# Attention row maxima turned by VectorE in 32x32 blocks instead of by TensorE, in a macaron block on eight cores

## The edit

The row maxima are padded to 32 columns and turned by VectorE in four blocks of 32x32, one unit after the pair's last maxima, straight into `m_turned`. The turns by TensorE, their places in the ring of shifted banks and ScalarE's copies are gone. TensorE's order in a unit is now shifted half 0, score half 1, score half 0, shifted half 1, in every unit; before it was so only in units with a turn. `turn_o` comes one unit earlier and ahead of the half-block weighted sums.

```diff
-TURN = 6
+FLIP = 4
-PV_AT, O_OUT, TURN_O = (5, 7, 9, 11), 12, 14
+PV_AT, O_OUT, TURN_O = (5, 7, 9, 11), 12, 13
...
-        m_stage = sb("m_stage", [P, 2, 2 * PARTS * T], F32R)
-        m_turned = sb("m_turned", [2 * PARTS * T, 2, P])
+        m_stage = sb("m_stage", [P, 2, BLOCK], F32R)
+        m_turned = sb("m_turned", [BLOCK, 2, P])
...
-        ring, place = [], {}
-        for k in range(UNITS + LEAD):
-            v, ago = divmod(k - TURN, UNITS_OF_PAIR)
-            if ago == 0 and 0 <= v < LAST_PAIR:
-                ring.append(("max", v))
-            if k >= LEAD:
-                ring += [("scores", k - LEAD, s) for s in range(2)]
...
+        ring = [(u, s) for u in range(UNITS) for s in range(2)]
...
 # SyncE, load_max
-                if v < LAST_PAIR:
-                    e.wait_ge(bank_used, place["max", v] + 1)
-                else:
-                    e.wait_ge(last_max_out, 1)
+                e.wait_ge(m_flipped, v + 1)
...
 # ScalarE
-            def max_out(n, v):
-
-                if v >= 2:
-                    e.wait_ge(m_in[v - 2], M_IN)
-                e.wait_ge(bank_filled, n + 1)
-                e.activation(m_turned[:, v % 2, :], ring_bank(n)[0:2 * PARTS * T, 0:P], ACT.Copy).then_inc(bank_used, 1)
...
 # VectorE
+            def flip_max(v):
+
+                e.wait_ge(m_low, v + 1)
+                if v >= 2:
+                    e.wait_ge(m_in[v - 2], M_IN)
+                for n in range(P // BLOCK):
+                    rows = slice(n * BLOCK, (n + 1) * BLOCK)
+                    i = e.transpose(m_turned[:, v % 2, rows], m_stage[rows, v % 2, :].bitcast(F32))
+                i.then_inc(m_flipped, 1)
...
                 if kind == "unit":
                     reduce_scores(index)
+                    v, after = divmod(index - FLIP, UNITS_OF_PAIR)
+                    if v >= 0 and after == 0:
+                        flip_max(v)
...
-            e.wait_ge(last_max_turned, 1)
-            e.wait_ge(m_in[LAST_PAIR - 2], M_IN)
-            e.tensor_copy(m_turned[:, LAST_PAIR % 2, :], s_pair[0][0:2 * PARTS * T, 1, 0:P]).then_inc(last_max_out, 1)
+            flip_max(LAST_PAIR)
...
 # TensorE
-            def turn_max(v):
-
-                n = place["max", v]
-                ring_free(n)
-                e.wait_ge(m_low, v + 1)
-                e.transpose(ring_bank(n)[0:2 * PARTS * T, 0:P], m_stage[:, v % 2, :].bitcast(F32), ident[:, :])\
-                    .then_inc(bank_filled, 1)
...
             for k in range(UNITS):
                 u = k - LEAD
-                v, ago = divmod(k - TURN, UNITS_OF_PAIR)
-                apart = ago == 0 and v >= 0
-                if apart:
-                    turn_max(v)
                 if u >= 0:
                     shifted(u, 0)
-                    if not apart:
-                        shifted(u, 1)
-                score(k, (1, 0) if apart else (0, 1))
-                if u >= 0 and apart:
+                    score(k, (1, 0))
                     shifted(u, 1)
+                else:
+                    score(k)
                 between(k)
+                g, rest = divmod(u - TURN_O, UNITS_OF_GROUP)
+                if g >= 0 and rest == 0:
+                    turn_o_between(g)
                 g, at = divmod(u - PV_AT[0], UNITS_OF_GROUP)
                 for n, step in enumerate(PV_AT):
                     if g >= 0 and at + PV_AT[0] in (step, step + 1):
                         weighted(g, n, at + PV_AT[0] - step, 2)
-                g, rest = divmod(u - TURN_O, UNITS_OF_GROUP)
-                if g >= 0 and rest == 0:
-                    turn_o_between(g)
...
-            e.transpose(s_pair[0][0:2 * PARTS * T, 1, 0:P], m_stage[:, LAST_PAIR % 2, :].bitcast(F32), ident[:, :])\
-                .then_inc(last_max_turned, 1)
```

More of the change, by code:

```diff
@@ L49, in build @@
     ROWS_IN = 16 * 2 * TERMS
+    BLOCK = 32
     M_IN = 16
@@ L167, in build @@
         s_ps, s_used = sem("s_ps"), sem("s_used")
-        last_max_turned, last_max_out = sem("last_max_turned"), sem("last_max_out")
-        m_high, m_low = sem("m_high"), sem("m_low")
+        m_high, m_low, m_flipped = sem("m_high"), sem("m_low"), sem("m_flipped")
         bank_filled, bank_used, pv_done = sem("bank_filled"), sem("bank_used"), sem("pv_done")
@@ L177, in pair_of, with place @@
             return v, v // PAIRS, v % PAIRS, u % UNITS_OF_PAIR
-        ring, place = [], {}
-        for k in range(UNITS + LEAD):
-            v, ago = divmod(k - TURN, UNITS_OF_PAIR)
-            if ago == 0 and 0 <= v < LAST_PAIR:
-                ring.append(("max", v))
-            if k >= LEAD:
-                ring += [("scores", k - LEAD, s) for s in range(2)]
-        for n, what in enumerate(ring):
-            place[what] = n
+        ring = [(u, s) for u in range(UNITS) for s in range(2)]
+        def place(u, s):
+            return 2 * u + s
         taken, score_place = [], {}
@@ L201, in score_bank @@
             return s_pair[n % 2]
-        drain = place["scores", UNITS - LEAD, 0]
+        drain = place(UNITS - LEAD, 0)
         drain_banks = [st_bank[(drain + n) % ST_BANKS] for n in range(ST_BANKS)] + [s_pair[1][:, s, :] for s in range(2)]
@@ L245, in load_max @@
                 g, hh = divmod(v, PAIRS)
-                if v < LAST_PAIR:
-                    e.wait_ge(bank_used, place["max", v] + 1)
-                else:
-                    e.wait_ge(last_max_out, 1)
+                e.wait_ge(m_flipped, v + 1)
                 e.dma_start(q_rows[MAX_ROWS, g, hh, :].bitcast(F32).rearrange("r (j l) -> r j l", l=P),
-                            m_turned[:, v % 2, :]).then_inc(m_in[v], 16)
+                            m_turned[0:2 * PARTS * T, v % 2, :]).then_inc(m_in[v], 16)
             load_x(A)
@@ L355, in split_max @@
                 if v >= 2:
-                    e.wait_ge(bank_filled, place["max", v - 2] + 1)
-                stage = m_stage[:, v % 2, :].rearrange("p (s t j) -> p s t j", s=2, t=PARTS)
+                    e.wait_ge(m_flipped, v - 1)
+                stage = m_stage[:, v % 2, 0:2 * PARTS * T].rearrange("p (s t j) -> p s t j", s=2, t=PARTS)
                 e.tensor_copy(stage[:, :, 0, :], row_max[:, v % 2, :, :]).then_inc(m_high, 1)
@@ L491, in o_out @@
                 e.activation(o_sb[:, :], shared[:, :], ACT.Copy).then_inc(o_out_done, 1)
[L493 to L501, removed]
+            parts_high(B, att[B].k_ps, k_parts, bk_c, att[B].k_hi, st_bank[1])
+            whole_out(B, 1, st_bank[1])
+            whole_out(B, 2, shared)
+            for n, (u, s) in enumerate(ring):
                 exponential(n, u, s)
@@ L836, in shifted @@
                     e.wait_ge(m_in[v], M_IN)
-                n = place["scores", u, s]
+                n = place(u, s)
                 ring_free(n)
@@ L851, in weighted @@
                         e.wait_ge(o_out_done, g)
-                e.wait_ge(bank_used, place["scores", UNITS_OF_GROUP * g + UNITS_OF_PAIR + kt, 1] + 1)
+                e.wait_ge(bank_used, place(UNITS_OF_GROUP * g + UNITS_OF_PAIR + kt, 1) + 1)
                 cols = slice(half * L // halves, (half + 1) * L // halves)
@@ L924, in _ @@
             e.wait_ge(s_used, len(taken))
-            e.wait_ge(m_low, LAST_PAIR + 1)
-            e.transpose(s_pair[0][0:2 * PARTS * T, 1, 0:P], m_stage[:, LAST_PAIR % 2, :].bitcast(F32), ident[:, :])\
-                .then_inc(last_max_turned, 1)
             shifted(UNITS - 8, 1)
```

## The computation

```python
x = x + 0.5 * ffn(layernorm(x)); x = x + attn(layernorm(x)); x = x + 0.5 * ffn(layernorm(x))

def attn(x, ...):
    q, k, v = (proj(wq, bq), proj(wk, bk), proj(wv, bv))     # (B, H, L, Dh)
    scores = jnp.einsum('bhqd,bhkd->bhqk', q, k) * (1.0 / math.sqrt(H))
    out = jnp.einsum('bhqk,bhkd->bhqd', jax.nn.softmax(scores, axis=-1), v)
    return jnp.einsum('bld,ed->ble', out.transpose(0, 2, 1, 3).reshape(B, L, D), wo) + bo
```

## The kernel as it stood

| | |
|---|---|
| median of 3 runs | 150.05 us (150.05 to 150.34) |
| profiled execution | 150.14 us, span 148.4 us on the slowest core |
| spans of the cores | 147.4 to 148.4 us, clock 0.996 to 1.000 |
| PE (TensorE matmul) busy | 139.7 us, 94% |
| DVE (VectorE) busy | 107.5 us, 72% |
| ACT (ScalarE) busy | 106.4 us, 72% |
| POOL (GpSimd) busy | 49.4 us, 33% |
| chain that ended last | PE 85%, ACT 6%, DVE 4% |

### Profiler output for the unedited kernel

The page is one execution under the profiler, slowest core; times in us unless marked ns, Lnnn a source line. Parts: engine busy times, 40 slices in busy tenths (PEclk is TensorE's granted clock), DMA queues, the critical chain, the costliest instruction groups (busy, mean ns, idle before and its releaser), DMA issues.

```text
span 148.4 us, 2995 instructions; the slowest of 8 cores (147.4 to 148.4 us)
## 1 busy us (share of the span) xinstructions
PE 139.7 (94%) x1056; PEld 78.4 (53%) x1056; DVE 107.5 (72%) x180; ACT 106.4 (72%) x208; POOL 49.4 (33%) x83
## 2 busy tenths in 40 slices
PE   4989999999999999999999999999999999799990
PEld 4979996555553434444344344444444352278790
DVE  0973539987999998998998988998997226436501
ACT  4079438699798897897897787897897878751350
POOL 7929991895873443041011011011011003202300
PEclk9999999999999999999999999999999999999999
DMA  4920000122233123222122110000000000000011
GB/s 146 233 100 0 4 12 4 35 53 55 78 90 80 50 51 81 73 71 76 39 71 71 43 39 2 2 4 2 2 0 7 2 0 2 0 4 2 0 71 71
DMA packets 4407, 6.41 MB, mean 43 GB/s; under 512 B 1096, under 2 KB 1704, under 8 KB 4392
## 3 DMA queue, kind: packets, MB, share of 16 engines
q1 hardware_dynamic: 4392, 6.22, 15.7%
HBM read 1.78 MB, written 0.52 MB: 16 GB/s over the span
## 4 chain that ended last, share of the span: by engine, by line
PE 85%; ACT 6%; DVE 4%; issue 2%; POOL 1%; DVEq 0%; POOLq 0%; ACTq 0%
PE shared L859 24%; PE st_bank L840 19%; PE s_pair L809 10%; PE st_bank L708 6%; PE shared L737 5%; PE st_bank L714 3%; PE s_pair L869 3%; PE shared L708 2%; PE s_pair L681 2%; PE st_bank L829 2%; PE st_bank L673 1%; PE s_pair L686 1%; ACT probs L476 1%; DVE stats L519 1%; ACT xn L405 1%
## 5 line engine op out<-in xcount | busy, mean ns | idle before, releaser
L616 DVE TENSOR_REDUCE row_max<-s_pair 128x2 f32<-128x1024 f32 x64 | 77.1, 1225 | 7.8 <-PE s_pair L809 7.0
L476 ACT ACTIVATE probs<-st_bank 128x512 f32<-128x512 f32 x122 | 65.7, 596 | 13.1 <-PE st_bank L840 11.6
L859 PE MATMUL shared<-probs,v_aug 128*32 128x256 f32 (+1 forms) x456 | 39.4, 417 | 0.5 <-ACT m_turned L484 0.2
L840 PE MATMUL st_bank<-q_rows,k_rows 64*128 64x512 f32 x122 | 36.8, 489 | 0.4 <-ACT probs L476 0.3
L809 PE MATMUL s_pair<-k_rows,q_rows 64*128 64x512 f32 x128 | 32.4, 428 | 0.2 <-DVE k_rows L562 0.2
L840 PEld LDWEIGHTS st_bank<-q_rows,k_rows 64*128 64x128 f32 x122 | 14.8, 183 | 21.2 <-ACT probs L476 13.4
L358 POOL CAST m_stage<-row_max 128x8 fp32r<-128x8 f32 x16 | 3.0, 189 | 59.0 <-DVE row_max L616 59.0
L859 PEld LDWEIGHTS shared<-probs,v_aug 128*32 128x32 f32 x456 | 9.2, 107 | 18.7 <-ACT probs L476 9.7
L809 PEld LDWEIGHTS s_pair<-k_rows,q_rows 64*128 64x128 f32 x128 | 13.9, 185 | 3.3 <-issue 1.3
L399 ACT ACTIVATE h<-s_pair,const 128x512 f32<-128x512 f32 x16 | 9.8, 692 | 6.3 <-PE s_pair L686 4.0
L297 POOL TENSOR_TENSOR rstd<-var_eps,minus_half 128x4 f32<-128x4 f32 x6 | 6.1, 1019 | 20.6 <-DVE var_eps L529 20.6
(11 more groups left out here) (120 smaller groups left out, 150.8 us busy)
## 6 DMA issues: line engine op xcount, KB each, us to landing
q_rows<-q_parts SPq DMA_DIRECT2D x28, 64.0 KB, 2.0
k_rows<-k_parts SPq DMA_DIRECT2D x28, 64.0 KB, 2.0
const<-in_consts SPq DMA_DIRECT2D x1, 640.0 KB, 7.1
res<-in_x SPq DMA_DIRECT2D x2, 256.0 KB, 2.9
h<-in_w SPq DMA_DIRECT2D x2, 256.0 KB, 5.7
out<-res SPq DMA_DIRECT2D x2, 256.0 KB, 2.1
q_rows<-m_turned SPq DMA_DIRECT2D x16, 8.0 KB
const<-in_consts SPq DMA_DIRECT2D x1, 72.0 KB, 5.6
```

Source lines behind the costliest of these rows:

```text
L476: e.activation(probs[:, v % PROB_SLOTS, kt, s, :], ring_bank(n)[:, :], ACT.Exp, scale=SCALE)\
L616: e.tensor_reduce(row_max[:, v % 2, :, t], score_bank(n)[:, :, :], AX.X, ALU.max).then_inc(s_used, 1)
L840: e.matmul(ring_bank(n)[:, :], k_rows[rows, g, hh, kt * P:(kt + 1) * P], q_rows[rows, g, hh, :], start=True, stop=True).then_inc(bank_fill ...
L859: i = e.matmul(shared[VW * n:VW * n + VW, cols], v_aug[:, b, kt, GROUP * c + n, :], probs[:, slot, kt, s, cols], start=(kt == 0 and half = ...
```

## A guess before measuring

The prediction took VectorE to set the pace in the attention loop. Its terms, 1.3 + 4.6 - 3.9 - 0.5 = +1.5 us, led to a forecast of 151.4 us, range 149.0 to 153.6 us.

## Timing with the edit

Run time went up by 4.0%.

The changed kernel takes 156.37 us (156.06 to 156.47) against 150.1 us, a ratio of 1.0404 with a 95% interval of 1.0383 to 1.0425. The profiled execution took 156.47 us, with a span of 154.6 us on its slowest core. That is slower, as forecast, but by 6.3 us where about 1.4 us was forecast, and outside the range. Ratios leave out executions that ran over 1.5% longer than the fastest of the same kernel with part of the cores at a lower clock; the longest of these, 165.17 us, was one of ten of the kernel that has only the order and output changes.

What follows compares the result with a forecast made beforehand.

Steps and rivals of the forecast that it cites:

- The price of a set of turns: On VectorE, once per head pair: four block turns of 32 columns were estimated at 0.42 us together.
- four small aggregations: VectorE instructions taken as the model for the turns: four, one behind the other, take 0.38 us.
- turns that do not overlap: Alternative for VectorE's block turns: at 0.16 us each without any overlap, the loop pays some 3 us more.
- That VectorE set the pace before: Attention loop, 50 to 110 us: VectorE sets the pace, with maxima 52.1 of 60 us and 5.6 us idle.
- The gapless run: Early in the attention loop, eleven maxima on VectorE run without a gap for 12.93 us.
- 4.6 - 3.9 = +0.7 us: Behind the early stretch: eleven sets of turns add 4.6 us, and VectorE idle time won back saves 3.9 us.
- The early stretch pays outright: In the gapless early stretch on VectorE, three sets of turns add their full length, 1.3 us.
- The idle time to be won back, 3.9 us: VectorE in the loop: interleaving in every unit and the earlier turned output win back about 70% of 5.6 us idle.
- The turned output ahead of the weighted sums: In the loop: the earlier turned output no longer waits behind weighted sums, sharing with interleaving the 3.9 us gain.

## Looking back

### Why the prediction was wrong: the turns cost twice the estimate, and the clock fell

The main cause of the slowdown is the length of VectorE's four 32x32 block turns, 0.84 us for each of 16 head pairs. With all four instructions in place, but reading the same 32 partitions so that they took 0.47 us, the kernel took 150.95 us (1.0062 of before); with 0.84 us it takes 156.37 us (1.0404). (That kernel also makes the scale of the exponential 100 times smaller, as its turned maxima are not the right ones; ScalarE's exponentials took 599 ns each in both.) On cores that kept their clock the spans were 146.6 and 152.1 us, against 148.0 us before. At 0.84 us VectorE paces the loop, a group of eight units (two head pairs) takes 11.73 us instead of about 11.3, and TensorE waits for it. One kernel does not fit by the length of the set alone: with one instruction in place of the four (0.2 us), but four DMAs behind it in place of one, it took 154.37 us, and TensorE waited for these DMAs.

**The price of a set of turns (the step that failed most).** The prediction took 0.42 us for four turns, from four small aggregations that took 0.38 us together. Measured are 0.84 us, four times 0.2 us one behind the other. The aggregations and the block turns differ in where they read. Each of the four turns reads another group of 32 partitions; with all four made to read the same group, and nothing else changed in them, the set fell to 0.47 us, so the starting partition is what keeps them from overlapping. The Trainium skill, page "VectorE: DVE Perf Modes", section "Two Vector instructions with no wait between them", has this rule: an instruction is held until every earlier one has finished if its input starts in another quadrant of 32 partitions than the last input read from the same memory. The trace agrees, at 0.84 against 0.47 us. The prediction did name turns that do not overlap, at some 3 us more, but as an aside and with no weight in its range: 151.4 + 3 us lies above its upper bound of 153.6 us. (Its terms add up to +1.5 us, which from 150.05 us gives 151.55 and not 151.4 us; that changes nothing here.)

**That VectorE set the pace before.** In the late stretch, the ten head pairs from the sixth to the sixteenth, it did not. Its maxima showed a mean of 1226 ns and 52.1 of 60 us busy, but a maximum whose scores lie ready takes 1.14 us (four in 4.57 us after the change, four in 5.00 us before). The 1.25 us were TensorE's beat: its shifted matmuls came every 1.23 to 1.25 us. Busy time thus hid some 0.1 us a unit (one maximum), 0.8 us a group of eight, beside the idle time that the prediction counted. The gapless run that the prediction quoted (eleven maxima in 12.93 us, 1.175 us each) already said so. At the set length that it assumed the late loop is therefore not a loss, where the prediction had 4.6 - 3.9 = +0.7 us behind the early stretch: with two of the four block turns left out (0.40 us) the ten pairs took 55.0 us, with all four from the same partitions (0.47 us) 54.65 us, against 56.3 us before. So it is luck that the kernel with two block turns took 151.5 us, next to the forecast of 151.4: on cores that kept their clock it was shorter than before (147.2 against 147.9 us), and cores that lost it set the time.

**The early stretch pays outright.** The direction was right, but it did not pay its full length. At full clock the stretch from the second to the sixth pair, with four sets, grew from 19.7 us to 20.5 us with sets of 0.47 us (1.9 us of turns), and with sets of 0.84 us (3.4 us of turns) to 21.5 us with the turned output put back and to 22.45 us with TensorE's order put back.

**The idle time to be won back, 3.9 us.** VectorE's idle time in front of its maxima did fall, from 5.6 to 3.0 us of 60, but the turns filled it, and with sets of 0.84 us no time came back. The new order of TensorE did no harm: undoing it left 156.27 us. The turned output ahead of the weighted sums, counted as a gain, turned into a loss: its PSUM bank comes free only behind a maximum that now stands behind a set of turns, and TensorE stood 0.96 us in front of it in each group. With it put back behind the weighted sums the kernel took 154.41 us (1.0263). Yet the same two moves without VectorE's turns gave 150.15 us (0.9979). The harm lies in the two together.

**The clock, which the prediction left out.** On most cores of the changed kernel TensorE ran at 1.2 GHz for nearly 7 us in the early stretch; on the profiled core it had been busy 4.04 of 5 us just before, instead of 4.62. The gaps alone do not decide it: with the turned output put back a core with the same 4.04 us kept its clock, and with one block turn in place of four a core that was busy 4.95 of 5 us lost it. But the fall came with the turns on VectorE: with the order and output changes alone, every core kept a mean clock of 0.995 or more in nine of ten executions. In 32 core records of the changed kernel 23 had a mean clock below 0.98, with a median span of 154.0 us, and the five at full clock 152.1 us; before, no core fell below 0.98. So of some 6.0 us between the usual spans 4.1 (152.1 - 148.0) are there at full clock, 2.4 of them also with the turned output put back (150.45 us), and 1.9 are the clock. One core is enough: with four turns from the same partitions most cores ended at 146.6 us, ahead of the 148.0 us of before, but one or two of eight mostly lost the clock, ended at 148.9 us, and set the time.

### What to carry to other kernels

Before work is moved to an engine with a high busy share, compare its instruction's spacing where the input lies ready with its mean where it follows another engine's beat; only the first is its price, and the difference is slack. Four small instructions are not four overlapping ones: look whether they start in the same 32 partitions, and price a set that walks over the partitions at its full duration times its count. When a change puts new waits into TensorE's stream, look at the granted clock of all cores, since the slowest sets the time.

### What was not expected of the hardware

- One VectorE turn of 128x32 takes 201 ns, as long as one of 32x32 at 200 ns: the price is that of the instruction, not of the partitions. Four in one need another layout behind them, and with four DMA issues of 0.57 us each on one queue (2.27 us together) the kernel won only 2.0 of the 6.3 us back (154.37 us). Whether a single DMA could fetch that layout is open: no run tried it. The Trainium skill, page "VectorE: DVE Perf Modes", section "Rules for kernel authors", asks of chained operations to "Minimize op *count*"; the trace agrees, as one turn of 201 ns did the work of four that took 0.84 us.
- Cores with the same program agree in the late stretch to 0.07 us and part only where the clock falls: with two of the four block turns left out, the early stretch took 20.73 us on the three cores that kept it, 21.85 us on one that lost it for a shorter time, and 22.7 to 23.0 us on four. TensorE's busy time just before does not tell them apart (4.04 of 5 us and kept, 4.95 and lost, in two kernels). What decides which core falls stays open.
